# Two attention layers in steps of eight heads, with array tiles and a product with ones

### Which function is being tuned?

```python
# first attention (per sequence, 12 heads of 64)
scores = jnp.einsum('bqhe,bkhe->bhqk', q, k) / math.sqrt(D_HEAD)
scores = jnp.where(causal[None, None], scores, -jnp.inf)
pattern = jax.nn.softmax(scores, axis=-1)
z = jnp.einsum('bhqk,bkhe->bqhe', pattern, v)
attn_out = jnp.einsum('bqhe,hed->bqd', z, W_O) + b_O
# second attention (12 heads of 16)
att = jax.nn.softmax(jnp.einsum('bhqd,bhkd->bhqk', q, k) * hd ** (-0.5), axis=-1)
o = jnp.einsum('bhqk,bhkd->bhqd', att, v).transpose(0, 2, 1, 3).reshape(B, S, D)
x = x + o @ proj_w + proj_b
```

### What does the change do?

A unit is now eight heads instead of four; a body has 12 steps instead of 24, with lags of 2 steps for transposes, 3 for the product with v and 4 for the output products.

- Scores of the first kind: q and k lie as pairs of heads in partitions 0 to 63 and 64 to 127. Two matmuls of 64 rows each, one per head, replace one matmul against a k with zero blocks (kbd is gone). The second kind does the same with groups of four heads, still with zero blocks within a group. Each half writes its own bank.
- Product with v: v is now the loaded operand, and the transposed probabilities stream. The result comes out transposed (head dimension on partitions), in two column tiles of 64 or four of 32. A second matmul with a matrix of ones gives the sums, repeated on all partitions of the tile, in another bank. The reciprocal and the multiplication are taken over the whole width, 384 or 192 columns.
- The transposes of z, their copies, and z1 and z2 are gone; the output products read z1T and z2T directly. The second one takes three products per sequence instead of two, as its rows are padded from 16 to 32 per head.
- Columns past 93 are no longer computed behind the scores, so the second kind needs no mask: ScalarE copies its scores from the bank, where VectorE added a mask before.
- k of the second kind is spread into its zero blocks by GpSimd alone.

```diff
-LAG_T, LAG_PV, LAG_PROJ = 3, 4, 6
+LAG_T, LAG_PV, LAG_PROJ = 2, 3, 4
...
-    return [(kind, g, u) for g in range(G) for u in range(UN) for kind, on in (("a", a), ("b", b)) if on]
+    return [(kind, half, i) for half in range(2) for i in range(3) for kind, on in (("a", a), ("b", b)) if on]
...
 # GpSimd
-                    pool.tensor_tensor(score[:, at], score[:, at], smax[:, at].unsqueeze(2).broadcast_to([SL, UH, SL]),
-                                       ALU.subtract).then_inc(s["shifted"], 1)
+                    for j in range(2):
+                        at = k % 3 * 2 + j
+                        pool.wait_ge(s["smax_done"], (b.units_before + k) * 2 + j + 1)
+                        pool.tensor_tensor(score[:, at, :, 0:S], score[:, at, :, 0:S], smax[:, at].unsqueeze(2).broadcast_to([SL, UH, S]),
+                                           ALU.subtract).then_inc(s["shifted"], 1)
...
 # ScalarE
+                    if 0 <= k < len(b.units) and b.units[k][0] == "b":
+                        for j in range(2):
+                            act.wait_ge(s["score_done"], (b.units_before + k) * 2 + j + 1)
+                            at_least(act, s["et_done"], (b.units_before + k) * 2 - 5 + j)
+                            act.copy(score[:, k % 3 * 2 + j, :, 0:S], s_bank[j][0:SL, 0:UH * SL].rearrange("p (h t) -> p h t", h=UH)[:, :, 0:S]).then_inc(s["score_out"], 1)
...
 # VectorE
-                        dve.tensor_tensor(score[:, k % 4].rearrange("p a b -> p (a b)"), s_bank[k % 2][0:SL, 0:UH * SL],
-                                          (causal if kind == "a" else padded)[:].rearrange("p a b -> p (a b)"), ALU.add).then_inc(s["score_out"], 1)
+                        if b.units[k][0] == "a":
+                            for j in range(2):
+                                dve.wait_ge(s["score_done"], (b.units_before + k) * 2 + j + 1)
+                                at_least(dve, s["et_done"], (b.units_before + k) * 2 - 5 + j)
+                                dve.tensor_tensor(score[:, k % 3 * 2 + j, :, 0:S], s_bank[j][0:SL, 0:UH * SL].rearrange("p (h t) -> p h t", h=UH)[:, :, 0:S],
+                                                  causal[:, :, 0:S], ALU.add).then_inc(s["score_out"], 1)
...
-                        dve.reciprocal(zinv[:, k % 2], z[:, :, w]).then_inc(s["zinv_done"], 1)
+                        dve.reciprocal(zinv[:, 0:width], z_bank[1][:, 0:width]).then_inc(s["zinv_done"], 1)
                         dve.wait_ge(s["zinv_done"], b.units_before + k + 1)
-                        dve.tensor_tensor(dst, z[:, :, 0:w], zinv[:, k % 2].unsqueeze(2).broadcast_to([SL, UH, w]), ALU.mult).then_inc(s["z_out"], 1)
+                        dve.tensor_tensor(dst.rearrange("p a b -> p (a b)"), z_bank[0][:, 0:width], zinv[:, 0:width], ALU.mult).then_inc(s["z_out"], 1)
...
 # TensorE, scores
-                    for j in range(2):
-                        c = 2 * u + j
-                        ins = pe.matmul(bank[0:SL, j * 2 * SL:(j + 1) * 2 * SL], qT[:, c, g * SL:(g + 1) * SL],
-                                        kbd[:, c, g].rearrange("p a b -> p (a b)"), start=True, stop=True)
+                        for j in range(2):
+                            rows_j = slice(64 * j, 64 * j + 64)
+                            ins = pe.matmul(s_bank[j][0:SL, at * SL:(at + 1) * SL], qT[rows_j, c, own], kT[rows_j, c, own], start=True, stop=True)
...
+                    for j in range(2):
+                        g, u = B_ENTRIES[2 * i + j]
+                        rows_j = slice(64 * j, 64 * j + 64)
+                        pe.matmul(s_bank[j][0:SL, 0:UH * SL], q2T[rows_j, u // 2, (2 * half + g) * SL:(2 * half + g + 1) * SL],
+                                  k2bd[rows_j, u // 2, :, 2 * half + g, :], start=True, stop=True).then_inc(s["score_done"], 1)
...
 # TensorE, product with v
-                        for h in range(UH):
-                            ins = pe.matmul(z_bank[k % 2][0:SL, h * w:(h + 1) * w], eT[:, k % 2, h * SL:(h + 1) * SL], v[:, g, u * UH + h, :], start=True, stop=True)
+                        pe.wait_ge(s["et_out"], (b.units_before + k) * 2 + 2)
+                        at_least(pe, s["z_out"], b.units_before + k)
+                        if kind == "a":
+                            for at in range(UH):
+                                g, c = A_ENTRIES[UH * i + at]
+                                own = slice(at * SL, (at + 1) * SL)
+                                for j in range(2):
+                                    pe.matmul(z_bank[0][64 * j:64 * j + 64, own], v1[0:S, 2 * half + g, 2 * c + j, :], eT[0:S, k % 2 * 2 + j, own], start=True, stop=True)
+                                for j in range(2):
+                                    ins = pe.matmul(z_bank[1][64 * j:64 * j + 64, own], ones_first[0:S, 0:64], eT[0:S, k % 2 * 2 + j, own], start=True, stop=True)
+                        else:
+                            for j in range(2):
+                                g, u = B_ENTRIES[2 * i + j]
+                                own = slice(j * SL, (j + 1) * SL)
+                                for r in range(UH):
+                                    pe.matmul(z_bank[0][32 * r:32 * r + 32, own], v2[0:S, 2 * half + g, UH * u + r, :], eT[0:S, k % 2 * 2 + j, r * SL:(r + 1) * SL], start=True, stop=True)
+                                for r in range(UH):
+                                    ins = pe.matmul(z_bank[1][32 * r:32 * r + 32, own], ones_first[0:S, 0:32], eT[0:S, k % 2 * 2 + j, r * SL:(r + 1) * SL], start=True, stop=True)
...
 # TensorE, posts
-                            for j in range(3):
-                                c = 3 * label[2] + j
-                                ins = pe.transpose(bank[:, j * SL:(j + 1) * SL], z1[:, g % 2, c * 128:(c + 1) * 128], ident[0:SL, 0:SL])
...
-                                ins = pe.matmul(bank[0:SL, 0:D], z1T[:, c, :], wo[:, c, :], start=c == 0, stop=c == PAIRS - 1)
+                                ins = pe.matmul(bank[0:SL, 0:D], z1T[:, g // 2, A_ENTRIES.index((g % 2, c)), :], wo[:, c, :], start=c == 0, stop=c == PAIRS - 1)
...
+                            for u in range(QUADS):
+                                ins = pe.matmul(bank[0:SL, 0:D], z2T[:, g // 2, B_ENTRIES.index((g % 2, u)), :], wp2[:, u, :], start=u == 0, stop=u == QUADS - 1)
```

More of the change, by code:

```diff
@@ L43 @@
 UH = 4
-UN = HEADS // UH
 PAIRS = HEADS * DH1 // 128
-SIXES = 2
+QUADS = HEADS // UH
+W2 = D + 64
+A_ENTRIES = [(g, c) for g in range(2) for c in range(PAIRS)]
+B_ENTRIES = [(0, 0), (0, 1), (0, 2), (1, 2), (1, 0), (1, 1)]
 TOPK = 2
@@ L91, in __init__ @@
         assert len(self.front) % RING == 0 and len(self.posts) % 2 == 0
-        self.steps = len(self.units) + LAG_PROJ + 2
+        self.steps = len(self.units) + LAG_PROJ
         self.units_before = count_before(n, i, units_of, 1)
@@ L128, in units_of @@
     a, b, _, _ = parts_of(n)
-    return [(kind, g, u) for g in range(G) for u in range(UN) for kind, on in (("a", a), ("b", b)) if on]
+    return [(kind, half, i) for half in range(2) for i in range(3) for kind, on in (("a", a), ("b", b)) if on]
 def posts_of(n, step):
     units, found = units_of(n), []
[L135 to L144, removed]
+    k = step - LAG_PROJ
+    if 0 <= k < len(units) and units[k][2] > 0:
+        kind, half, i = units[k]
+        found.append(("wo" if kind == "a" else "pj", 2 * half + i - 1))
+    for k, after in enumerate((("wo", G - 2), ("wo", G - 1))):
         if parts_of(n)[3] and after in found:
-            found += [("nT", k)]
+            found.append(("nT", k))
     return found
@@ L161, in all_posts_of @@
 def all_posts_of(n):
-    return [label for step in range(len(units_of(n)) + LAG_PROJ + 2) for label in posts_of(n, step)]
+    return [label for step in range(len(units_of(n)) + LAG_PROJ) for label in posts_of(n, step)]
 def program(nc, t, out):
@@ L298, in program @@
         qT = sb("qT", [128, PAIRS, GT])
[L299 to L307, removed]
+        q2T = sb("q2T", [128, 2, GT])
+        k2T = sb("k2T", [128, 2, GT])
+        score = sb("score", [SL, 6, UH, SL])
+        smax = sb("smax", [SL, 6, UH])
+        eT = sb("eT", [SL, 4, UH * SL])
+        zinv = sb("zinv", [128, UH * SL])
+        z1T = sb("z1T", [128, 2, len(A_ENTRIES), SL])
+        z2T = sb("z2T", [128, 2, len(B_ENTRIES), SL])
         rt = {n: sb(f"rt_{n}", [SL, G, E]) for n in ("logit", "eq", "mark", "pick1", "rest", "pick2", "sel", "before", "pos", "at")}
@@ L380, in attn_loads @@
                 rows_c = slice(c * HALF, (c + 1) * HALF)
-                pairs += [(wqkv2[:, c, :], t["L0_ffn_qkv_w"][rows_c, :]), (wp2[:, c, :], t["L0_ffn_proj_w"][rows_c, :]),
-                          (wgate[:, c, :], t["L0_ffn_gate_w"][rows_c, :])]
+                w_c = t["L0_ffn_qkv_w"][rows_c, :]
+                for k in range(2):
+                    pairs += [(wqkv2[:, c, k * W2:k * W2 + D], w_c[:, k * D:(k + 1) * D]), (wqkv2[:, c, k * W2 + D:(k + 1) * W2], w_c[:, k * D + 128:(k + 1) * D])]
```

(149 more changed lines are left out.)

31 lines of the change are left out of this document (12 added, 19 removed).

### What does the profiler show before the change?

One profiled execution on the slowest core, in us unless ns is written; L12 is line 12 of the kernel. 1 busy time (PEld: TensorE's weight loads), 2 busy tenths in 40 slices (PEclk: granted clock), 3 DMA queues, 4 the chain that ended last, 5 costly groups with the idle time before them and its releaser, 6 DMA issues.

```text
span 1321.2 us, 24107 instructions
## 1 busy us (share of the span) xinstructions
PE 1138.9 (86%) x7685; PEld 1021.9 (77%) x7685; DVE 758.7 (57%) x2073; ACT 518.8 (39%) x1099; POOL 475.9 (36%) x482
## 2 busy tenths in 40 slices
PE   1867999998999999999999899897942899999990
PEld 0655997986887887887898698695732899999990
DVE  4187364748657666567556665666551455555554
ACT  0433645554454454345345444441401233333330
POOL 5470223435435435434533632733621112211220
PEclk9878999989889889699599899896655999999996
DMA  9401000000000000000000000000008711111138
GB/s 182 98 21 46 10 1 9 1 19 14 7 10 19 10 10 16 11 5 14 17 0 18 18 0 10 19 1 9 19 15 201 186 40 39 42 39 42 39 86 236
DMA packets 62944, 52.19 MB, mean 40 GB/s; under 512 B 29071, under 2 KB 57220, under 8 KB 62869
## 3 DMA queue, kind: packets, MB, share of 16 engines
q1 hardware_dynamic: 42003, 35.90, 10.8%
q0 software_dynamic: 11024, 12.83, 3.7%
q10 hardware_dynamic: 9842, 2.57, 1.1%
HBM read 32.69 MB, written 18.48 MB: 39 GB/s over the span
## 4 chain that ended last, share of the span: by engine, by line
PE 41%; issue 18%; POOL 12%; DMA 7%; DVE 3%; ACT 1%; SPq 1%; DVEq 0%; POOLq 0%
PE bank L1561 9%; PE bank L1573 6%; PE bank L1509 6%; POOL score L739 5%; POOL xs_d L749 4%; PE bank L1529 3%; PE bank L1496 3%; PE bank L1381 3%; PE bank L1427 3%; DMA r_d<-h_keep 2%; PE bank L1418 2%; DMA y_d<-y_row,xt 2%; POOL k2bd L765 2%; PE bank L1532 1%; PE bank L1547 1%
## 5 line engine op out<-in xcount | busy, mean ns | idle before, releaser
L739 POOL TENSOR_TENSOR score<-score,smax 96x384 f32<-96x384 f32 x192 | 158.2, 826 | 207.7 <-DVE smax L1179 205.8
L1509 PE MATMUL bank<-v,eT 96*96 96x65 f32 (+1 forms) x1536 | 171.7, 253 | 0.0
L1509 PEld LDWEIGHTS bank<-v,eT 96*96 96x96 f32 x1536 | 165.3, 183 | 0.9
L1561 PE MATMUL bank<-xT,w_now 96*128 96x128 f32 (+1 forms) x1296 | 156.3, 277 | 3.2 <-DVE w_now L480 1.8
L926 ACT COPY eT<-bank 96x384 f32<-96x384 f32 x192 | 91.3, 475 | 172.6 <-PE bank L1496 170.5
L1561 PEld LDWEIGHTS bank<-xT,w_now 96*128 96x128 f32 (+1 forms) x1296 | 154.5, 194 | 3.9 <-DVE xT L1270 3.9
L799 POOL DMA_INDIRECT y_d<-y_row,xt x54 | 51.9, 961 | 240.6 <-DVE y_row L1293 240.6
L1496 PEld LDWEIGHTS bank<-ident,score 96*96 96x96 f32 x768 | 83.4, 136 | 70.3 <-ACT score L930 46.5
L1496 PE MATMUL bank<-ident,score 96*96 96x96 f32 x768 | 106.5, 266 | 25.7 <-ACT score L930 25.6
L1573 PE MATMUL bank<-w_now,hidT 128*128 128x192 f32 x648 | 115.6, 329 | 0.0
L930 ACT ACTIVATE score<-score 96x384 f32<-96x384 f32 x192 | 100.2, 522 | 27.0 <-POOL score L739 26.9
(11 more groups left out here) (239 smaller groups left out, 2131.1 us busy)
## 6 DMA issues: line engine op xcount, KB each, us to landing
experts_w<-in_L_ffn_w SPq DMA_DIRECT2D x16, 576.0 KB
xt<-xs_d SPq DMA_DIRECT2D x54, 97.0 KB, 1.9
r_d<-h_keep SPq DMA_DIRECT2D x8, 279.0 KB
txt_d<-txt_h SPq DMA_DIRECT2D x22, 84.0 KB, 1.7
h_in<-txt_d SPq DMA_DIRECT2D x8, 231.0 KB
last_r<-r_d SPq DMA_DIRECT2D x3, 576.0 KB, 7.3
last_ya<-y_d SPq DMA_DIRECT2D x3, 576.0 KB, 8.6
last_yb<-y_d SPq DMA_DIRECT2D x3, 576.0 KB, 7.3
```

The costliest lines, as they stand in the source:

```text
L739: pool.tensor_tensor(score[:, at], score[:, at], smax[:, at].unsqueeze(2).broadcast_to([SL, UH, SL]), ALU.subtract).then_inc(s["shifted"], 1)
L1509: ins = pe.matmul(z_bank[k % 2][0:SL, h * w:(h + 1) * w], eT[:, k % 2, h * SL:(h + 1) * SL], v[:, g, u * UH + h, :], start=True, stop=True)
L1561: ins = pe.matmul(banks[2 + h][:, j * 128:(j + 1) * 128], w1_now[0:HALF + c, p % 2, c, first:first + 128], xT[0:HALF + c, p % 2, c, :], st ...
```

### What were the times without the change?

| | |
|---|---|
| time, median of 3 runs | 1329.89 us (1300.34 to 1334.24) |
| profiled execution, own time | 1323.15 us |
| its span | 1321.2 us |
| PE (TensorE) busy | 1138.9 us, 86%, 7685 instructions |
| PEld (weight loads) busy | 1021.9 us, 77% |
| DVE (VectorE) busy | 758.7 us, 57%, 2073 instructions |
| ACT (ScalarE) busy | 518.8 us, 39% |
| POOL (GpSimd) busy | 475.9 us, 36% |
| mean granted TensorE clock | 0.884 of full speed |

### What was expected?

TensorE bound the kernel before; after, VectorE's 8.4 to 9.6 us a pair would match TensorE's old 9.1. Adding 0.5 us of waiting a pair, about 20 us, to 1330 gave 1350 us, range 1235 to 1410.

### Faster or slower?

New time over old: 1.0261, so slower.

The changed kernel takes 1344.0 us (median, 1340.8 to 1344.3); the kernel before, 1319.4 us in the runs set beside it (1300.3 to 1334.2). The ratio is 1.0261, 95% interval 1.0187 to 1.0334: slower, by some 25 us of the medians; whether by more than 2%, the interval leaves open. The ratio goes by the fast runs alone, so it is not that of the two medians.

A forecast was written before the change was run, and what follows sets the result against it.

The forecast's parts named there:

- VectorE gives back what TensorE gains: Attention steps: TensorE falls from about 9.1 to 6.6 us per pair, but VectorE then needs 8.4 to 9.6 us.
- 20 us on top of 1330 us: Attention steps: 0.5 us of waiting a pair, 6 x 8 x 0.5, about 20 us, added to 1330.
- The tiles overlap: TensorE's array: tiles in different rows or columns really overlap; if not, the second products alone make it 1400 us.
- TensorE would need 6.6 us a pair, a gain of 120 us: TensorE, eight heads of both kinds: 1.3 scores, 1.3 transposes, 2.0 products, 2.0 projections; gain 2.5 x 6 x 8.
- The work moves to VectorE as busy time, plus 0.5 us of waits a pair: Attention steps: VectorE takes over TensorE's old 9.1 us; one z bank and shorter lags add 0.5 us a pair.
- the 9.1 us: TensorE before, eight heads of both kinds: 6.6 us plus roughly 2.5 for a projections share and transposes of z.
- The rival: Reciprocal streams one element per ns, VectorE needs 5.6 us, TensorE binds at 6.6: about 1215 us; over 2% faster: 0.30.

### Why was the prediction right?

The main cause of the slowdown is the reciprocal. The sums come out of the product with ones as 384 or 192 columns instead of 4, so VectorE inverts all of them, at 6.3 ns per column: 2.56 and 1.35 us per eight heads where it spent 0.17 per four. With a plain copy in its place the kernel took 1232.5 us instead of 1344.0, so the wide reciprocals cost 112 us more than copies would. All the rest of the change, with these copies in it, is worth 86 us: that run against the 1318.8 us of the kernel before beside it. 111.6 - 86.4 leaves a slowdown of 25 us.

Point by point:

- *VectorE gives back what TensorE gains* (forecast 1350 us, measured 1344). Held. The forecast was 20 us on top of 1330 us; measured were 25 us on top of 1319.4. The reciprocal was sized from a 4-column reciprocal of 173 ns beside a 4-column multiplication of 158, as 6 to 8 ns per column; it measured 6.3. VectorE's sum for a pair of units was put at 8.4 to 9.6 us; by the rows after it is 2 x 0.535 (masks) + 4 x 0.527 (maxima) + 2.56 + 0.56 + 1.35 + 0.36 + 0.5 (residuals) = 8.5.
- *The tiles overlap* (the condition for TensorE's gain). Held: for 96 columns, float32 products in two column tiles start every 41 ns, in four every 20 ns, where an untiled product takes 85. The time went to 1232.5 us as soon as VectorE was out of the way, which products one after the other would not have allowed.
- *TensorE would need 6.6 us a pair, a gain of 120 us.* Too much: the rest of the change gave 86 us. In rows at full clock the scores take 0.86 + 0.82 us instead of 1.3, the transposes 2 x 0.73 instead of 1.3, the products with v and ones 1.5 + 0.8 instead of 2.0, the output products on average 2.1: about 7.5 us. Against the 9.1 us that the forecast put for a pair before, (9.1 - 7.5) x 48 pairs is 77 us, near the 86 measured with the copy.
- *The work moves to VectorE as busy time, plus 0.5 us of waits a pair.* The size came out, the mechanism was only half of it. In the changed kernel neither engine is full over a body's steps. In the sixth body TensorE is busy for 62.00 and VectorE for 56.56 of 76.03 us (us, busy time of PE, PEld, DVE, ACT, POOL, then PEclk):

```profile
643.89:719.92 76.03, 62.00 (x681) 50.53 (x681) 56.56 (x94) 27.31 (x63) 34.38 (x39) 0.78 0.04 10
```

With the reciprocal moved behind the multiplication, where nobody waits for it, VectorE had more to do (0.55 and 0.34 us of copies a pair) and the kernel took 1294.2 us, 50 less. There VectorE's time binds, at 59.3 of 63.2 us of a body's steps, and TensorE's waits for z1T (what that multiplication writes) from 400 to 900 us fell from 28.0 us to 2.7. In the changed kernel a loop binds as well: one pair of banks holds z and its sums, so the next product waits for reciprocal and multiplication, and the reciprocal waits for the product. It shows best late in the first body, which has units of the first kind alone. TensorE there, after:

```profile
180.68 0.39 PE L1498 MATMUL bank<-eT,v 93*64 93x96 f32 x4 [0.56 <-DVE z1T L1182]
...
185.56 0.59 PE L1498 MATMUL bank<-eT,v 93*64 93x96 f32 x4 [2.51 <-DVE z1T L1182]
```

and VectorE:

```profile
182.26 2.56 DVE L1180 RECIPROCAL zinv<-bank 128x384 f32<-128x384 f32 x1 [1.46 <-PE bank L1500]
184.85 0.56 DVE L1182 TENSOR_TENSOR z1T<-bank,zinv 128x384 f32<-128x384 f32 x1
```

A unit takes 4.88 us (180.68 to 185.56). Products from 180.68, reciprocal and multiplication from 182.26 to 185.41, the next products at 185.56: the loop has no gap, and both engines wait in it, TensorE for 2.51 us.

- *The rival, a time of about 1215 us if the reciprocal streamed at the pace of other passes.* Its condition did not hold, but its size nearly did: 1232.5 us with the copy.
- *The granted clock* had no term of its own in the sum. TensorE's clock was 0.859 of full speed after and 0.884 before; the steps of a body at a clock of 0.77 to 0.78 last 75.5 us before and 73.4 to 76.0 after. With TensorE's instructions unchanged, the clock was 0.805 with the reciprocal done twice (one run, 1534.1 us), 0.859 with it once, 0.884 with it moved behind the multiplication and 0.903 with the copy. A good part of the reciprocal's price comes in this way: over the steps behind the fronts of seven bodies (480 us, 379 with the copy) TensorE is busy for 390 against 333 us and idle for 91 against 46. In the first body, whose steps grew from 34.9 to 47.5 us (34.5 with the copy), the clock is 0.71 after, and 1.00 in the kernel before and with the copy; TensorE is busy there for 40.1 us against 28.3 with the copy and idle for 7.4 against 6.2. No run holds the clock fixed, so why it falls stays open: where VectorE keeps TensorE waiting, the two come together.
- *Luck.* That the forecast lies within 6 us of the measured time is in part luck. The 20 us were an allowance that no row gave, and half of the 24 us by which the steps of seven bodies grew lies in the first body, where there are no pairs of both kinds to count and the clock was lower.

The Trainium skill, page "TensorEngine Tiling (Array Packing)", section "PSUM Bottleneck", says that tiling speeds up TensorE but not what empties the banks, which may then become the bottleneck. The traces agree: the emptying of the z banks of the first kind takes 3.1 us, the products that fill them 1.5. With the copy it takes 1.1 us, and TensorE is busy for all 8.53 us of a pair with two output products.

### What carries over to other kernels?

When a product with ones spreads the sums over many columns, every column must be inverted: count the reciprocal by its columns, and invert while the sums are still one per row, or make it something else than a reciprocal on the engine that empties the banks (no run here tried either). A gain on the binding engine is bounded by the second engine's new sum per step, and by the loops through a single buffer: a slow operation between "product done" and "bank free" costs more than the same operation one place later (1344 against 1294 us here, with the clock that came with each). A 15 ns surplus on a tiny instruction may be a per-element cost; multiply it by the new width.

### What did the runs show of the hardware?

- The reciprocal on VectorE takes 6.3 ns per column (2558 ns for 384, 1348 for 192), from a bank or from SBUF alike (2558 and 2553), six times a multiplication.
- Array tiles work for float32 products, each of which stands as two records in the trace (16 for eight calls): where an untiled record takes 85 ns per 96 columns, 64-row tiles bring scores of 96 columns to 54 ns per record (16 in 0.86 us, in the kernel with the copy, from 515.55 to 516.41), two column tiles to 41 ns, four to 20 ns.
